# Removing 35 products of zeros between the own chunk's attention and the last router (two AdaLN layers, 8 cores)

## Chip, cores and metric

One Trainium2 chip, all 8 of its NeuronCores. The cores run the same program and do not wait for one another; the time of an execution is that of the slowest core, in device microseconds. Cores 0 to 3 are on one die, cores 4 to 7 on the other.

## What is computed

1024 tokens of width 256 go through two layers. Layer 0 is a Mamba mixer (a scan over 1024 tokens with 512 channels and 16 states) and a dense projection with LoRA experts; layer 1 is an mLSTM attention with a gated MLP and a mixture of experts. Both layers modulate their inputs with shift, scale and gate. Cut to the end of layer 1, which the change touches:

```python
x1  = x + (sigmoid(o_pre) * h_norm) @ w_out            # attention's output and its input
h2  = rmsnorm(x1, norm2_w)
att = x1 + (silu(h2 @ w_gate) * (h2 @ w_up)) @ w_down  # MLP, inner width 1024
x   = x + ga * att
h   = layernorm(x) * (1 + cb) + sb
s   = sigmoid(h @ gate_w.T)                            # router: 16 experts, the two best
x   = x + gb * (shared_mlp(h) + sum of 2 experts, weighted)
```

## The kernel before

Every core computes layer 0 for all 1024 tokens, since the scan runs over all of them, and layer 1's keys and values for all tokens too. From there on each core has a chunk of its own, 128 tokens, and works on that alone: attention, output projection, MLP, router, experts. All matmuls of this tail have 128 tokens on one side, so each takes a fraction of a microsecond, and between them stand short operations of VectorE (DVE) and ScalarE (ACT) on one 128x256 tile.

The program is written by hand: each engine has its own list of instructions, run in order, and semaphores tie them together. TensorE's list for the tail, with the line numbers of the profile:

- L1014, L1021, L1024: the sum of weighted keys and values, the own scores times values, the queries times the state. L1024 signals `inter_mm`, and a chain of DVE steps (L2007 to L2023, with a square root on ACT, L1435) makes `ho`, the normalised attention.
- `clear(1)` and four instructions of L1031 put the attention's input `ho1` into bank 1.
- L1034: `ho` transposed (two instructions). ACT copies it to `hoT` (L1437).
- L1040: `hoT` times `wout1`, added to bank 1. ACT copies the sum to `x1` (L1439).
- L1045: `x1` into bank 3, as the start of the MLP's sum. DVE and ACT meanwhile normalise `x1` to `x1n` (L2033 to L2037, root L1441).
- L1049: `x1n` transposed. ACT weights it into `h2T` (L1444).
- L1059: gate and up projection, 64 instructions of 128x128 in f32; ACT's silu and DVE's product come in halves. L1067: the down projection, 16 instructions.
- After it DVE does the residual and the last layernorm (L2046 to L2052, root L1452), while ACT then loads a table (L1453).
- L1074: `xno` transposed. ACT modulates it (L1456). L1079: the router's logits.
- L1088: the experts' two up projections in f16, by batches. The first 72 instructions are issued ahead of `dw_ready`; DVE works out the routing weights at the same time (L2063 to L2069). L1137 transposes them, L1107 spreads them, L1116 is the down projection.

Between these stand calls of `keep_warm(n, b)`. It issues n matmuls of a tile of zeros (`zero16`, bf16) with itself, 128 rows by 512 columns, into PSUM bank b, whose contents nobody reads. They wait for no semaphore and nobody waits for them. In the profile all of them are at L545, the line inside the function. Two like it stand elsewhere and are not touched: at the start of the program, and one ahead of layer 1's keys.

Of the kernel before, what the change touches and what calls it, by code (L numbers as in the profile page):

```python
# [70 lines left out]
def adaln_two_layers(nc, d, out):  # L71
    ctx = ExitStack()
    with ctx:
# [460 lines left out]
        def _(pe):  # L534
# [3 lines left out]
            def clear(b):  # L538
                return mm(ps[:, b, :], zero16[:, 0:P], zero16[:, :], start=True, stop=False)
# [3 lines left out]
            def keep_warm(n, b, alone=True):  # L543
                for _ in range(n):
                    mm(ps[:, b, :], zero16[:, 0:P], zero16[:, :], start=alone, stop=alone)  # L545
# [479 lines left out]
                .then_inc(s["inter_mm"], 1)  # L1025


            keep_warm(13, 4)
            clear(1)
            for k in range(KC):  # L1030
                mm(ps[:, 1, k * P:(k + 1) * P], ho1[:, k, :], ident[:], start=False, stop=False)  # L1031
# [2 lines left out]
                last = nc.tensor.transpose(ps[:, 2, k * P:(k + 1) * P], ho[:].rearrange("p h v -> p (h v)")[:, k * P:(k + 1) * P],  # L1034
                                           ident[:])
            last.then_inc(s["own_T"], 1)
            keep_warm(3, 4)
            pe.wait_ge(s["hoT_out"], 1)
            for k in range(KC):
                last = mm(ps[:, 1, 0:D], hoT[:, k, :], wout1[:, k, :], start=False, stop=k == KC - 1)  # L1040
            last.then_inc(s["x1_mm"], 1)
            keep_warm(5, 4)

            pe.wait_ge(s["x1_sb"], 1)
            mm(ps[:, 3, 0:D], ident[:], x1[:], start=True, stop=False)  # L1045
            keep_warm(2, 4)
            pe.wait_ge(s["x1n_ready"], 1)
            for k in range(KC):
                last = nc.tensor.transpose(ps[:, 2, D + k * P:D + (k + 1) * P], x1n[:, k * P:(k + 1) * P], ident[:])  # L1049
            last.then_inc(s["own_T"], 1)  # L1050
            keep_warm(4, 4)

            pe.wait_ge(s["ld_gateup"], 32)
            pe.wait_ge(s["h2_ready"], KC)
# [13 lines left out]
            last.then_inc(s["down2_mm"], 1)  # L1068


            keep_warm(8, 4)
            pe.wait_ge(s["ln4_norm"], 1)
            for k in range(KC):
                last = nc.tensor.transpose(ps[:, 7, k * P:(k + 1) * P], xno[:, k * P:(k + 1) * P], ident[:])  # L1074
# [1123 lines left out]
```

## Time and profile before

| | |
|---|---|
| runs | 363.30, 363.36, 362.92 us; median 363.3 |
| profiled execution | 363.01 us |
| its slowest core (3), first to last instruction | 361.0 us |
| spans of all cores | 356.4 to 361.0 us |
| PE (matmul) busy on core 3 | 328.9 us, 91% |
| mean granted clock of TensorE on core 3 | 0.972 |

The span runs from a core's first instruction to its last; the 2.0 us between 361.0 and 363.01 lie around it. "Clock" is the share of TensorE's full 2.4 GHz that was granted; the rows know 1.00 and 0.50 (1.2 GHz), and a mean over a stretch lies between them where the clock changed in it.

### The profile page before, as it was taken

To read this page: it belongs to the slowest core of one execution; us is meant where nothing else is said; L and a number is where in the kernel's file an instruction comes from. 1 tells how busy PE (TensorE), PEld (TensorE's weight loads), DVE (VectorE), ACT (ScalarE), POOL (GpSimd) and SP (SyncE) were. 2 spreads that over 40 slices of the span, in tenths; PEclk is the share of its full clock that TensorE was granted. 3 is DMA by queue.
4 is the path that set the end of the run, shared out by engine and by line. 5 is a ranking of instruction groups with operands and counts; after the bars stand their busy time and mean duration, and the time that the engine had idled before them with its cause. 6 is when DMAs were issued, how large, how long until landed. Compare 5 with 4: busy or idle time off the path is not lost.

```text
span 361.0 us, 5890 instructions; the slowest of 8 cores (356.4 to 361.0 us)
## 1 busy us (share of the span) xinstructions
PE 328.9 (91%) x2235; PEld 260.6 (72%) x2235; DVE 270.7 (75%) x439; ACT 236.4 (65%) x392; POOL 183.8 (51%) x102
## 2 busy tenths in 40 slices
PE   8899999999989899898799999799879969999795
PEld 3546469988778688796699998687657535677684
DVE  0598469999999999999869799544488558633674
ACT  3684778999999999989959996133155533033321
POOL 1131492999999999799759789400000003000133
PEclk9999999999999999999969999999899977999999
DMA  5806005112021221621551110008994000000000
GB/s 88 280 3 176 1 0 120 46 45 61 29 60 58 63 56 35 232 60 29 127 106 31 59 31 0 2 4 243 331 336 161 0 1 0 2 0 0 2 2 15
DMA packets 11115, 26.11 MB, mean 72 GB/s; under 512 B 2608, under 2 KB 3248, under 8 KB 10320
## 3 DMA queue, kind: packets, MB, share of 16 engines
q1 hardware_dynamic: 10944, 25.72, 24.8%
q8 instruction: 17, 0.28, 0.3%
q14 instruction: 10, 0.08, 0.1%
q10 hardware_dynamic: 144, 0.03, 0.0%
HBM read 25.55 MB, written 0.20 MB: 71 GB/s over the span
## 4 chain that ended last, share of the span: by engine, by line
PE 57%; ACT 19%; DVE 12%; issue 5%; POOL 3%; DMA 3%; SPq 0%; POOLq 0%; DVEq 0%; ACTq 0%
ACT sw L1300 7%; ACT dA_ring L1289 7%; PE ps L723 7%; PE ps L747 7%; DVE st_ring L1758 4%; PE ps L921 4%; PE ps L591 3%; PE ps L762 3%; DMA wcol<-in_wcol_dram 3%; POOL st_ring L1563 2%; PE ps L873 2%; PE ps L721 2%; PE ps L1059 2%; PE ps L550 2%; PE ps L640 2%
## 5 line engine op out<-in xcount | busy, mean ns | idle before, releaser
L1556 POOL TENSOR_TENSOR st_ring<-st_ring,cbc 128x2048 f32<-128x2048 f32 x30 | 136.8, 4562 | 19.0 <-DVE st_ring L1758 14.1
L1300 ACT ACTIVATE sw<-uT,bct 128x512 f32<-128x512 f32 x120 | 85.3, 711 | 9.3 <-PE ps L723 7.5
L1289 ACT ACTIVATE dA_ring<-dt_,aneg 128x512 f32<-128x512 f32 x128 | 90.3, 710 | 0.0
L1758 DVE TENSOR_TENSOR_SCAN st_ring<-dA_ring,carry,ps 128x512 f32<-128x512 f32 x64 | 78.4, 1268 | 7.7 <-PE ps L723 4.0
L723 PE MATMUL ps<-ident,sw 128*128 128x128 f32 x480 | 74.6, 279 | 7.8 <-DVE st_ring L1758 4.8
L1758 DVE TENSOR_TENSOR_SCAN st_ring<-dA_ring,ps 128x512 f32<-128x512 f32 x64 | 74.5, 1206 | 4.2 <-ACT dA_ring L1289 2.4
L747 PE MATMUL ps<-ident,st_ring 128*128 128x128 f32 x512 | 75.5, 277 | 1.1 <-POOL st_ring L1563 1.1
L747 PEld LDWEIGHTS ps<-ident,st_ring 128*128 128x128 f32 x512 | 61.3, 145 | 6.2 <-issue 4.2
L723 PEld LDWEIGHTS ps<-ident,sw 128*128 128x128 f32 x480 | 56.0, 144 | 13.4 <-ACT sw L1300 7.8
L1592 POOL TENSOR_TENSOR ks<-kk,wkt 128x512 f32<-128x512 f32 x2 | 2.6, 1321 | 57.3 <-ACT wkt L1426 57.3
L1601 POOL TENSOR_TENSOR g<-hT,g 128x512 f16<-128x512 f32 (+2 forms) x7 | 7.4, 1054 | 47.4 <-DVE g L2089 47.4
L545 PE MATMUL ps<-zero 128*128 128x512 bf16 x78 | 20.8, 414 | 1.5 <-POOL eps L1482 1.5
L1711 DVE SCALAR_TENSOR_TENSOR hc<-ps,small,hc 128x511 f32<-128x511 f32 (+2 forms) x24 | 17.7, 746 | 1.2 <-POOL hc L1508 0.7
L545 PEld LDWEIGHTS ps<-zero 128*128 128x128 bf16 x78 | 8.1, 106 | 10.8 <-issue 3.1
L598 PE MATMUL ps<-wmix,hT 128*128 128x512 f32 x32 | 15.4, 602 | 0.0
L591 PE MATMUL ps<-hT,wmix 128*128 128x512 f32 x32 | 14.7, 598 | 0.6 <-DVE hT L1668 0.4
L762 PE MATMUL ps<-wo,hc 128*128 128x256 f32 x64 | 15.1, 382 | 0.1
L1621 DVE BATCH_NORM_STATS2 st<-x 128x6 f32<-128x256 f32 x24 | 8.5, 414 | 8.6 <-DMA x<-in_x_dram 8.4
L1088 PE MATMUL ps<-h,w 128*128 128x128 f16 x200 | 12.8, 219 | 0.4
L1465 ACT ACTIVATE hT<-ps 128x512 f32<-128x512 f32 (+2 forms) x7 | 3.8, 551 | 13.9 <-PE ps L1107 13.8
L762 PEld LDWEIGHTS ps<-wo,hc 128*128 128x128 f32 x64 | 11.6, 190 | 1.7 <-issue 0.3
L921 PE MATMUL ps<-wkvif,hT 128*128 128x400 f32 x32 | 11.9, 509 | 1.0 <-ACT hT L1370 1.0
(330 smaller groups left out, 505.8 us busy)
## 6 DMA issues: line engine op xcount, KB each, us to landing
cbc<-c_rows SPq DMA_DIRECT2D x32, 256.0 KB, 3.4
w<-in_w_dram SPq DMA_DIRECT2D x3, 1600.0 KB, 22.7
wmix<-in_win_dram SPq DMA_DIRECT2D x2, 512.0 KB, 7.9
wg<-in_wg_dram SPq DMA_DIRECT2D x1, 1024.0 KB, 9.8
wu<-in_wu_dram SPq DMA_DIRECT2D x1, 1024.0 KB, 12.8
wd<-in_wd_dram SPq DMA_DIRECT2D x1, 1024.0 KB, 15.3
dt_<-in_wcol_dram SPq DMA_DIRECT2D x1, 768.0 KB, 7.6
uT<-in_wcol_dram SPq DMA_DIRECT2D x1, 768.0 KB, 9.1
```

The lines of the kernel that those rows point to most:

```text
L545: mm(ps[:, b, :], zero16[:, 0:P], zero16[:, :], start=alone, stop=alone)
L591: last = mm(ps[:, b, :], win[:, k, j * P:(j + 1) * P], hT[:, k, th * HT:(th + 1) * HT], start=k == 0, stop=k == KC - 1)
L598: last = mm(ps[:, b, :], hT[:, k, c * P:(c + 1) * P], win[:, k, E:], start=k == 0, stop=k == KC - 1)
L723: last = nc.tensor.transpose(dst, sw[:, k % 2, c, j * P:(j + 1) * P], ident[:])
L747: last = mm(ps[:, c, j * P:(j + 1) * P], st_ring[:, k % RING, j, c * P:(c + 1) * P], ident[:], start=False, stop=k % NS == NS - 1 and j == ...
L762: last = mm(ps[:, b, (c % 2) * D:(c % 2 + 1) * D], hc[:, j, c * P:(c + 1) * P], wo0[:, j, :], start=j == 0, stop=j == EC - 1)
L921: last = mm(ps[:, b, 0:n], h[:, k], w[:, k, :], start=k == 0, stop=k == KC - 1)
L1289: A(dA_ring[:, i % (2 * EC), :], dt_[:, j, half(th)], ACT.Exp, scale=aneg[:, n, j:j + 1])\
L1300: ins = A(sw[:, k % 2, c, :], uT[:, th * HC + c, :], ACT.Copy, scale=bct[:, th * HC + c, n:n + 1])
L1556: tt(states, states, over(cbc[:, k % RING, :].unsqueeze(1), [P, EC, HT]), ALU.mult).then_inc(s["cmul_done"], 1)
L1711: last = V.scalar_tensor_tensor(out_, ps[:, b, 0:HT - n], small0[:, j, k:k + 1], out_, ALU.mult, ALU.add)
L1758: V.tensor_tensor_scan(st_ring[:, r, j, :], dA_ring[:, i % (2 * EC), :], ps[:, 4 + i % 3, :], first, ALU.mult, ALU.add).then_inc(s["scan_d ...
```

## The change

Six calls of `keep_warm` are removed, with 13, 3, 5, 2, 4 and 8 matmuls. Nothing else is edited: no wait, no bank, no order of other work.

```diff
-            keep_warm(13, 4)
             clear(1)
             for k in range(KC):
                 mm(ps[:, 1, k * P:(k + 1) * P], ho1[:, k, :], ident[:], start=False, stop=False)
...
             last.then_inc(s["own_T"], 1)
-            keep_warm(3, 4)
             pe.wait_ge(s["hoT_out"], 1)
             for k in range(KC):
                 last = mm(ps[:, 1, 0:D], hoT[:, k, :], wout1[:, k, :], start=False, stop=k == KC - 1)
             last.then_inc(s["x1_mm"], 1)
-            keep_warm(5, 4)
 
             pe.wait_ge(s["x1_sb"], 1)
             mm(ps[:, 3, 0:D], ident[:], x1[:], start=True, stop=False)
-            keep_warm(2, 4)
             pe.wait_ge(s["x1n_ready"], 1)
...
             last.then_inc(s["own_T"], 1)
-            keep_warm(4, 4)
...
             last.then_inc(s["down2_mm"], 1)
 
 
-            keep_warm(8, 4)
             pe.wait_ge(s["ln4_norm"], 1)
```

## Rows read from the trace of the kernel before

**Rows 1.** The cores: span, mean granted clock.
```profile
core 0: 360.6 us, clock 0.972
core 1: 356.4 us, clock 0.979
core 3: 361.0 us, clock 0.972
```

**Rows 2.** Core 3, the chain that ended last: start us, us, what.
```profile
315.13 0.65 PE ps L545 x3
...
319.47 0.86 PE ps L545 x4
320.33 7.33 PE ps L1059 x64
327.65 3.47 PE ps L1067 x16
```

**Rows 3.** Core 3, the removed matmuls from 285 us on, by line.
```profile
L545 PE MATMUL ps<-zero 128*128 128x512 bf16 x35 | 8.5, 379 | 0.0
```

**Rows 4.** Core 3, timeline of the tail: start us, us, engine.
```profile
309.82 0.69 PE L1024 MATMUL ps<-sbd,qT 128*128 128x264 f32 x2
310.35 2.97 PE L545 MATMUL ps<-zero 128*128 128x512 bf16 x13
...
314.69 0.44 PE L1034 MATMUL ps<-ident,ho 128*128 128x128 f32 x2 [0.71 <-DVE ho L2023]
...
315.61 1.12 PE L1040 MATMUL ps<-wout,hoT 128*128 128x256 f32 x4
...
317.65 0.59 PE L1045 MATMUL ps<-x,ident 128*128 128x256 f32 x2
...
319.03 0.44 PE L1049 MATMUL ps<-ident,x1n 128*128 128x128 f32 x2 [0.36 <-DVE x1n L2037]
...
330.95 1.89 PE L545 MATMUL ps<-zero 128*128 128x512 bf16 x8
333.74 0.44 PE L1074 MATMUL ps<-ident,xno 128*128 128x128 f32 x2 [0.90 <-DVE xno L2052]
335.30 0.59 PE L1079 MATMUL ps<-wg,hT 128*128 128x16 f32 x4 [1.13 <-ACT hT L1456]
336.00 4.19 PE L1088 MATMUL ps<-h,w 128*128 128x128 f16 x72
...
342.29 0.62 PE L1107 MATMUL ps<-dwp,selx 96*128 96x128 bf16 x8 [0.71 <-DVE dwp L1698]
```

**Rows 5.** Core 3, what hands over beside the removed matmuls, timeline.
```profile
315.16 0.38 ACT L1437 ACTIVATE hoT<-ps 128x256 f32<-128x256 f32 x1 [1.30 <-PE ps L1034]
315.60 0.73 PEld L1040 LDWEIGHTS ps<-wout,hoT 128*128 128x128 f32 x4 [0.32 <-ACT hoT L1437]
319.50 0.62 ACT L1444 ACTIVATE h2T<-ps,small 128x128 f32<-128x128 f32 x2 [1.11 <-PE ps L1049]
320.24 0.86 PEld L1059 LDWEIGHTS ps<-h2T,wg 128*128 128x128 f32 x7 [0.41 <-issue]
333.06 1.28 ACT L1453 ACT_TABLE_LOAD   x1
```

**Rows 6.** Core 3, stretches: length, busy us (count) of PE, PEld, DVE, ACT, POOL, granted clock, DMA.
```profile
289.70:293.00 3.30, 0.44 (x2) 0.20 (x2) 1.40 (x7) 2.63 (x7) 0.00 (x0) 0.99 0.00 0
293.00:299.80 6.80, 6.58 (x16) 3.37 (x16) 3.88 (x13) 0.16 (x1) 0.00 (x0) 0.50 0.00 1
303.20:306.60 3.40, 3.40 (x10) 2.54 (x9) 3.27 (x6) 2.51 (x3) 0.00 (x0) 0.50 0.00 0
180.40:187.10 6.70, 6.70 (x34) 6.70 (x34) 3.84 (x3) 2.54 (x5) 4.11 (x1) 0.50 0.65 120
310.50:320.30 9.80, 8.73 (x44) 4.60 (x41) 7.35 (x20) 2.14 (x7) 0.00 (x0) 1.00 0.01 2
```

**Rows 7.** Core 2, the same view.
```profile
289.10:306.20 17.10, 16.77 (x34) 8.67 (x35) 11.36 (x24) 3.02 (x5) 2.72 (x3) 0.50 0.00 0
```

**Rows 8.** Core 3, four transposes at either clock, timeline.
```profile
179.69 0.60 PE L723 MATMUL ps<-ident,sw 128*128 128x128 f32 x4
...
181.56 1.06 PE L723 MATMUL ps<-ident,sw 128*128 128x128 f32 x4
```

**Rows 9.** Core 1, two stretches around the last router.
```profile
327.70:331.10 3.40, 1.62 (x17) 1.32 (x18) 1.59 (x6) 2.60 (x5) 0.00 (x0) 1.00 0.00 0
331.10:334.50 3.40, 3.40 (x36) 3.40 (x34) 2.85 (x18) 1.31 (x2) 0.00 (x0) 0.51 0.02 5
```

**Rows 10.** Core 1, timeline of the same place.
```profile
329.81 0.59 PE L1079 MATMUL ps<-wg,hT 128*128 128x16 f32 x4 [1.12 <-ACT hT L1456]
330.50 5.82 PE L1088 MATMUL ps<-h,w 128*128 128x128 f16 x72
...
337.70 0.62 PE L1107 MATMUL ps<-dwp,selx 96*128 96x128 bf16 x8 [0.38 <-DVE dwp L1698]
```

## Prediction, made before the changed kernel ran

> **What bounds the kernel now.** I read the cores first. Core 3 ends last with 361.0 us, core 0 is 0.4 us behind it, and core 1 is 4.6 us shorter [rows 1]. Each core's end is its own, so the time is that of whichever of them is latest. The profiled execution took 363.01 us, 2.0 us more than core 3's span, and lies 0.3 us under the median of the runs, 363.3.
>
> Then I followed the chain that ended last through the tail. From 310.5 us on it alternates: a few matmuls, a handful of DVE and ACT steps of 0.2 to 0.4 us, a few matmuls again. Only the MLP is a long piece of TensorE alone, 7.33 us in L1059 and 3.47 us in L1067 [rows 2]. The removed matmuls, 35 of them, are busy for 8.5 us [rows 3]. The chain books two groups of them, 0.65 and 0.86 us, 1.51 us in all [rows 2]; the other four groups are not on it.
>
> Last I read the timeline and the granted clock. Between 310.50 and 320.30 us TensorE is busy for 8.73 of 9.80 us and has its full clock [rows 6]. What the reader is to see is what it would be busy with if L545 were gone: after L1024 (until 310.5) and the six instructions of `clear(1)` and L1031, some 0.9 us, there is nothing until L1034 at 314.69, then 0.44, 1.12, 0.59 and 0.44 us of work, 2.6 us in all, until the MLP starts at 320.3 [rows 4]. That is a stretch of 8.9 us with 2.6 us of work, and its first 3.3 us are empty. Between the end of L1067 at 331.1 and L1088 at 336.00 there are 0.44 and 0.59 us in 4.9 us [rows 2, 4].
>
> **The change, part by part.**
>
> *What is taken off the path.* The chain puts two groups at 1.51 us, but the timeline shows who is late. `hoT` is written by ACT until 315.16 + 0.38 = 315.54, and L1040 loads its weights at 315.60; `h2T` is written until 319.50 + 0.62 = 320.12, and L1059 loads at 320.24 [rows 5]. So the filler stood in for a wait that was there anyway, and its removal gives between 0 and 0.06 + 0.12 = 0.18 us. I take 0, since a handover from ACT to TensorE costs some hundredths itself. The other four groups end ahead of DVE results: TensorE is idle 0.71, 0.36 and 0.90 us before L1034, L1049 and L1074 [rows 4]. Removing them gives nothing.
>
> *What the clock does.* Core 3 shows four low stretches; I use three. After 289.70 to 293.00, with 0.44 us of work in 3.30, the clock was 0.50 (1.2 GHz) for 6.8 us. The one from 303.20 lasted 3.4 us and the one from 180.40 lasted 6.7 us, although TensorE was busy all through both of them [rows 6]. The best witness is core 1: ahead of its router, after the eight filler matmuls, it was busy for 1.62 of 3.40 us, and from 331.1 us on the clock was at 0.51 [rows 9]. The change makes the stretch of 8.9 us with 2.6 us of work (29%), and one of 4.9 us with 1.03 us (21%). Both are emptier than core 1's 48%. So I expect the clock to fall in both places on every core, and to come back only once the MLP, or L1088, has run densely for a while.
>
> The rule that speaks against this: the Trainium skill, "TensorE: Matmul & The Clock Gate", section "What's actually happening", ties the return to half rate to a window in which the engine was idle. Read strictly, with an idle piece of 3.3 us at most and short work after it, it could leave the clock up, and the sum would be 363.3 in place of what follows. Core 1's row, where the clock fell after a stretch 48% busy, speaks for the fall.
>
> *The price at half clock.* Four transposes of 128x128 take 0.60 us at full clock and 1.06 us at half [rows 8], 0.11 us more for each. So dense matmuls at half clock lose half a microsecond per microsecond of low clock.
>
> *Term 1, small matmuls in the first stretch.* If the clock falls before L1034, its two transposes and the two of L1049 lose 0.22 us each, and L1040, four of 256 columns or eight times 128, loses 0.85 us. All of them are on the chain; L1045 has DVE's 1.4 us beside it as cover and costs nothing. Bounds: 0 (the clock falls just before the MLP) and 1.3 us. The 3.3 us before L1034 are the emptiest piece, so the fall will be early more often than late: I take 0.8 us.
>
> *Term 2, the MLP.* L1059 and L1067 are dense and all on the chain. Low stretches lasted 3.4, 6.7 and 6.8 us [rows 6], and the MLP's share of one depends on when it fell. At the least I count 2.2 us inside it, which costs 1.1 us; at the most 5.6 us, 2.8 us. I take 4.0 us, which costs 2.0 us.
>
> *Term 3, router and experts.* Core 1 gives this price directly. Its L1088 x72 took 5.82 us against 4.19, and from L1079 to L1107 it took 337.70 - 329.81 = 7.89 us against 342.29 - 335.30 = 6.99 on core 3, 0.90 us more [rows 4, 10]. The difference between 1.63 and 0.90 is the 0.71 us that core 3's TensorE waits for DVE's `dwp` before L1107 [rows 4]: the routing weights cover the first 0.7 us of any loss. If the low stretch is longer than core 1's or L1079 is in it too (four weight loads and products, up to 0.4 us, ahead of the whole DVE chain), the price rises to 2.3 us; if it mostly lies in the gap, it is 0.4 us. L1074 costs nothing: its 0.44 us end at 334.18, ACT's table load ends at 333.06 + 1.28 = 334.34 [rows 4, 5], which hides 0.16 of the 0.22 us. I take 1.5 us, above core 1, since without the eight filler matmuls the fall is earlier.
>
> *Sum.* 0.8 + 2.0 + 1.5 = 4.3 us. On the profiled execution's own time that is 363.0 + 4.3 = 367.3; on the median 363.3 + 4.3 = 367.6 us. The bounds together are 1.5 and 6.4 us, 364.8 and 369.7. The slowest cores, 0 and 3, had no fall in the tail before, so they pay in full; core 1, which had one, is 4.6 us shorter and does not set the time. Nothing else is queued differently: the removed matmuls hold no semaphore and bank 4 is restarted by L1059.
>
> **The rivals.** "Within 0.2%" here is 0.7 us, about what a measurement of this kernel can tell from no change.
>
> *One place only (0.11).* The clock falls at one of the two places, or the low stretch lies almost wholly in the gap at the other. For it speaks that the moment of the fall differs between cores (293.0 on core 3, 331.1 on core 1). Then 1.1 to 2.0 us remain of the sum: about 365.0. Against it: the latest of eight cores counts, and each would have to be lucky.
>
> *The clock stays up (0.04).* Only a really idle stretch lowers it, and the gaps are cut by small work. This is also the case in which the change does not do what it could; the rule of "TensorE: Matmul & The Clock Gate" named above leads here. Time: 363.3 less 0 to 0.18, so 363.2. Core 1's fall speaks against it.
>
> *Faster (0.02).* The chain is right and my reading of the handovers is wrong: L545's 0.65 and 0.86 us at 315.13 and 319.47 are a queue that L1040 and L1059 stand in. The full price would be 1.5 us: 361.8. It decides if the low clock costs under 0.8 us together. Against it are the ACT ends at 315.54 and 320.12, 0.06 and 0.12 us before the loads.
>
> *The clock does not come back (0.04).* Core 2 stayed at 0.50 for 17.1 us, from 289.10 to 306.20, while busy for 16.77 us of it [rows 7]. If f32 work of this kind can't raise it, the whole of L1059 and L1067 runs at half: 10.8 us for term 2 in place of 2.0, some 376 us. Against it: the stretch from 180.40, with f32 transposes and products of one column, ended after 6.7 us [rows 6], and the MLP is denser than that.
>
> *The forecast (0.79).* Both places, 367.6 us, its own range 365.5 to 369.7.
>
> **Numbers.** The forecast's and "one place" cases are slower by over 0.7 us, as is the last rival: 0.94. Within 0.7 us: 0.04. Faster: 0.02. The range must leave out no more than 2 in 10: it runs from 365.0, in the middle of "one place", to 369.5, close under the upper bound of the sum.
>
> **What would show it.** In the changed profile: granted clock 0.50 for several microseconds between about 313 and 327 us on core 3 and again around 337 to 342; the step from L1034 to L1040's end longer by up to 1.1 us; L1059 x64 at 8.4 to 10 us in place of 7.33; L1088 x72 at 5.5 us or more in place of 4.19, and no wait for `dwp` before L1107; DVE's and ACT's steps between them unchanged to 0.02 us; L1040 and L1059 starting within 0.1 us of ACT's end as now. The prediction is wrong if the clock reads 1.00 from 310 us to the start of the MLP's matmuls, or if a low stretch there ends before they start.

## The result, and the profile after

The kernel without the 35 products took 368.29 us (median of 4 runs, 367.64 to 369.33) against 363.33 us: ratio 1.0137, 95% interval 1.0102 to 1.0171, so 5.0 us slower. The forecast was 367.6 us, range 365.0 to 369.5.

Four of the eight cores of the profiled execution (368.35 us); it is core 5 that ends last now:

```profile
core 1: 366.1 us, clock 0.942
core 2: 360.3 us, clock 0.960
core 3: 365.0 us, clock 0.946
core 5: 366.6 us, clock 0.942
```

Every core's mean clock is lower than any in [rows 1], on both dies alike. Six cores end between 365.0 and 366.6 us; cores 2 and 6 at 360.3. The line numbers after the removed lines are 1 to 6 lower: L1033 is L1034 of before, L1038 L1040, L1045 L1049, L1054 L1059, L1062 L1067, L1068 L1074, L1073 L1079, L1082 L1088 and L1101 L1107.

Core 5, timeline of TensorE in the tail:

```profile
314.25 0.69 PE L1033 MATMUL ps<-ident,ho 128*128 128x128 f32 x2 [3.51 <-DVE ho L2017]
315.41 2.07 PE L1038 MATMUL ps<-wout,hoT 128*128 128x256 f32 x4 [0.47 <-ACT hoT L1431]
...
319.79 0.69 PE L1045 MATMUL ps<-ident,x1n 128*128 128x128 f32 x2 [0.61 <-DVE x1n L2031]
321.29 3.75 PE L1054 MATMUL ps<-h2T,wg 128*128 128x128 f32 x16 [0.81 <-ACT h2T L1438]
324.83 3.19 PE L1054 MATMUL ps<-h2T,wu 128*128 128x128 f32 x16
327.86 1.95 PE L1054 MATMUL ps<-h2T,wg 128*128 128x128 f32 x16
...
331.43 3.62 PE L1062 MATMUL ps<-wd,xn 128*128 128x256 f32 x16
337.68 0.69 PE L1068 MATMUL ps<-ident,xno 128*128 128x128 f32 x2 [2.63 <-DVE xno L2046]
339.36 1.01 PE L1073 MATMUL ps<-wg,hT 128*128 128x16 f32 x4 [0.99 <-ACT hT L1450]
340.21 6.21 PE L1082 MATMUL ps<-h,w 128*128 128x128 f16 x72
...
347.80 0.62 PE L1101 MATMUL ps<-dwp,selx 96*128 96x128 bf16 x8 [0.38 <-DVE dwp L1692]
```

The same core by stretches (length, busy of PE, PEld, DVE, ACT, POOL, then the granted clock):

```profile
313.80:327.40 13.60, 10.78 (x39) 8.39 (x40) 4.11 (x10) 3.58 (x7) 0.00 (x0) 0.50 0.00 1
331.40:334.40 3.00, 3.00 (x16) 2.66 (x16) 0.69 (x1) 0.34 (x1) 0.00 (x0) 1.00 0.00 0
337.70:344.50 6.80, 5.81 (x47) 5.44 (x48) 4.01 (x21) 3.35 (x6) 0.00 (x0) 0.50 0.01 2
```

What to see: in front of L1033 TensorE now idles 3.51 us, and the clock is at half right after, for 13.6 us, until 6.1 us into the MLP. L1054 runs in four groups of 16. The first two take 3.54 and 3.03 us from their start to the next group's, the last two 1.79 and 1.78; before, all four took 1.78 to 1.86 (core 3). A second low stretch of 6.8 us lies over the router. Against core 3 of before [rows 4], start to start, with L1059's first start there at 320.27:

| step | before | after | more |
|---|---|---|---|
| L1034 to L1049 | 319.03 - 314.69 = 4.34 | 319.79 - 314.25 = 5.54 | 1.20 |
| L1049 to L1059 | 1.24 | 321.29 - 319.79 = 1.50 | 0.26 |
| L1059 to L1067, the MLP | 327.49 - 320.27 = 7.22 | 331.43 - 321.29 = 10.14 | 2.92 |
| L1067 to L1107, router | 342.29 - 327.49 = 14.80 | 347.80 - 331.43 = 16.37 | 1.57 |

That is 5.95 us. Core 5 reaches this tail 0.44 us earlier than core 3 did (314.25 against 314.69), and the span grew by 5.6 us; 0.1 us is left to the rest.

The eight cores do not pay the same. From L1034 to L1107 they took 27.60 to 28.52 us before and take 31.03 to 33.55 us now. The two steps ahead of the MLP cost 1.4 to 1.5 us more on every core, but the MLP costs 1.35 to 2.93. It costs least on core 6, whose clock fell at 310.2 us and was back 2.8 us into its MLP. Core 6, a stretch, then timeline:

```profile
310.20:320.40 10.20, 7.42 (x23) 5.04 (x24) 4.07 (x10) 2.97 (x6) 0.00 (x0) 0.50 0.01 2
```

```profile
317.64 3.37 PE L1054 MATMUL ps<-h2T,wg 128*128 128x128 f32 x16 [0.81 <-ACT h2T L1438]
...
326.21 3.62 PE L1062 MATMUL ps<-wd,xn 128*128 128x256 f32 x16
```

The rival "faster" disputes two handovers, and this shows them (core 5, timeline of ACT and of weight loads):

```profile
314.97 0.39 ACT L1431 ACTIVATE hoT<-ps 128x256 f32<-128x256 f32 x1 [1.54 <-PE ps L1033]
315.41 1.35 PEld L1038 LDWEIGHTS ps<-wout,hoT 128*128 128x128 f32 x4 [0.88 <-ACT hoT L1431]
320.51 0.63 ACT L1438 ACTIVATE h2T<-ps,small 128x128 f32<-128x128 f32 x2 [1.36 <-PE ps L1045]
321.26 3.48 PEld L1054 LDWEIGHTS ps<-h2T,wg 128*128 128x128 f32 x16 [1.18 <-issue]
```

The loads start 0.05 and 0.12 us after ACT's end, as with the products in between (0.06 and 0.12, [rows 5]). So the 1.51 us that the chain booked on the products [rows 2] were time in which TensorE would have waited anyway; experiment 3 tests this at full clock.

In a few executions of the first four experiments below and in many of the later ones, those of the kernel before included, pairs of cores show a mean clock of 0.79 to 0.92, so cores under 0.93 are left out of the mean spans, and an execution with such a core does not count for the times (the lowest clock in the changed kernel's own runs is 0.938).

### The profile page after: what moved, and what is told of

The parts are those of the page before. It is cut to its first block, busy times and chain, and to the rows that moved or that the text cites. A ratio compares the mean times of both kernels' runs of the same rounds, so it can differ in the third digit from the quotient of the medians.

```text
span 366.6 us, 5820 instructions; the slowest of 8 cores (360.3 to 366.6 us)
## 1 busy us (share of the span) xinstructions
PE 328.8 (90%) x2200; PEld 262.0 (71%) x2200; DVE 270.7 (74%) x439; ACT 237.0 (65%) x392; POOL 183.9 (50%) x102
## 4 chain that ended last, share of the span: by engine, by line
PE 63%; ACT 16%; DVE 11%; issue 5%; POOL 3%; POOLq 0%; DVEq 0%; ACTq 0%
PE ps L723 7%; PE ps L747 7%; ACT sw L1294 6%; ACT dA_ring L1283 6%; DVE st_ring L1752 5%; PE ps L921 3%; PE ps L591 3%; PE ps L762 3%; PE ps L1082 3%; PE ps L545 3%; PE ps L1054 3%; POOL st_ring L1557 2%; PE ps L721 2%; PE ps L598 2%; PE ps L640 2%
## 5 line engine op out<-in xcount | busy, mean ns | idle before, releaser
L747 PE MATMUL ps<-ident,st_ring 128*128 128x128 f32 x512 | 74.6, 275 | 1.1 <-POOL st_ring L1557 1.1
L747 PEld LDWEIGHTS ps<-ident,st_ring 128*128 128x128 f32 x512 | 60.4, 144 | 6.2 <-issue 4.2
L1082 PE MATMUL ps<-h,w 128*128 128x128 f16 x200 | 14.8, 238 | 0.1
L1082 PEld LDWEIGHTS ps<-h,w 128*128 128x128 bf16 x200 | 13.9, 109 | 0.5 <-ACT hT L1459 0.4
L545 PE MATMUL ps<-zero 128*128 128x512 bf16 x43 | 12.4, 448 | 1.5 <-POOL eps L1476 1.5
```

Source lines behind the costliest of these rows:

```text
L747: last = mm(ps[:, c, j * P:(j + 1) * P], st_ring[:, k % RING, j, c * P:(c + 1) * P], ident[:], start=False, stop=k % NS == NS - 1 and j == ...
L1082: last = mm(ps[:, b + r, q * P:(q + 1) * P], w[:, k, ic * P:(ic + 1) * P], h16[:, part, k, :], start=(k == 0 and part == 0), stop=(k == KC ...
```

## Experiments

A time is the slowest of eight cores, and each core's clock falls at its own moment. So beside the ratios the mean span of a kernel's single cores is given, over all its executions, less the cores named above. For the kernel before it is 358.8 us (222 spans, experiments 1 to 4), 359.0 (72) and 358.8 (56) on three chips; for the changed kernel it is 363.5 (32), 4.5 to 4.7 us more. Each experiment is compared with the kernel before on its own chip.

**1. Only the eight products before the router put back.**

```diff
             last.then_inc(s["down2_mm"], 1)
+            keep_warm(8, 4)
```

> Of the six groups only the eight products before the last router are put back. Theory (the clock is the whole cost, and the two places add up): the first place keeps its loss of about 4.4 us in the slowest core (after's core 5: 1.2 us from L1033 to L1045 and 3.2 us from L1045 to the down projection), the router's 1.4 to 1.5 us mostly go: 366.5 to 367.2 us, ratio about 1.010. The step from the down projection's first matmul to the router's logits stays 7.8 us, and the 72 matmuls of the experts' up projections take 4.2 us on cores with no fall there. Rival (the loss is one thing, a clock that is low from the attention on; eight products late in the tail give nothing back): 368.3 us, as with all removed.

Measured: 367.30 us, ratio 1.0117 (1.0083 to 1.0150); mean span 363.0, 4.2 us more than before. The first place kept its loss on every core, 13.7 us of low clock on each. The router's place came back fully on one core of eight only. Core 0, then core 1, timeline:

```profile
340.66 0.59 PE L1079 MATMUL ps<-wg,hT 128*128 128x16 f32 x4 [1.12 <-ACT hT L1456]
341.35 5.82 PE L1088 MATMUL ps<-h,w 128*128 128x128 f16 x72
...
348.55 0.62 PE L1107 MATMUL ps<-dwp,selx 96*128 96x128 bf16 x8 [0.38 <-DVE dwp L1698]
```

```profile
338.88 0.59 PE L1079 MATMUL ps<-wg,hT 128*128 128x16 f32 x4 [1.13 <-ACT hT L1456]
339.58 4.19 PE L1088 MATMUL ps<-h,w 128*128 128x128 f16 x72
345.87 0.62 PE L1107 MATMUL ps<-dwp,selx 96*128 96x128 bf16 x8 [0.71 <-DVE dwp L1698]
```

From L1079 to L1107 it is 7.89 us on seven cores and 6.99 on core 1. So the eight products shorten the low stretch at the router to 3.4 us (6.8 on six cores without them), but do not prevent it; the 1.57 us go down to 0.90. That is why the ratio is above the 1.010 that was expected. The ratio alone does not rule out the rival that the eight give nothing back, since its interval overlaps that of the changed kernel; the steps at the router do.

**2. Only those eight removed.**

```diff
             last.then_inc(s["down2_mm"], 1)
-            keep_warm(8, 4)
```

> The five groups of the first place (13, 3, 5, 2, 4) are kept, only the eight before the router are removed. Theory: the first place is as before, MLP 7.2 us from first matmul to the down projection; the router's place costs 1.4 to 1.5 us on every core, less where it cost 0.9 before: 364.7 to 365.0 us, ratio about 1.004. Rival (the removal at the router is covered by the wait for the routing weights, 0.7 us, and the fall there is as in cores 1, 4 and 5 before): at most 363.8 us, ratio under 1.0015.

Measured: 365.40 us, ratio 1.0035 (1.0012 to 1.0058), mean span 359.8, 1.0 us more. Core 4, timeline:

```profile
319.48 2.02 PE L1059 MATMUL ps<-h2T,wg 128*128 128x128 f32 x16
...
326.69 3.62 PE L1067 MATMUL ps<-wd,xn 128*128 128x256 f32 x16
334.51 1.00 PE L1079 MATMUL ps<-wg,hT 128*128 128x16 f32 x4 [1.04 <-ACT hT L1456]
335.35 6.37 PE L1088 MATMUL ps<-h,w 128*128 128x128 f16 x72
343.10 0.62 PE L1107 MATMUL ps<-dwp,selx 96*128 96x128 bf16 x8 [0.38 <-DVE dwp L1698]
```

The MLP takes its old 7.21 us, the router's place 343.10 - 326.69 = 16.41 us, 1.61 more; on all eight cores it takes 16.13 to 16.46 us and has 6.8 us of low clock. The rival, a fall as on cores 1, 4 and 5 before (15.70 us there), falls by these steps and by the median; the interval of the ratio just reaches under its cap of 1.0015. Places one and two give 1.17% and 0.35%, both together 1.37%: within the intervals they add up.

**3. Only the two groups that the chain booked removed (3 and 4).**

```diff
             last.then_inc(s["own_T"], 1)
-            keep_warm(3, 4)
...
             last.then_inc(s["own_T"], 1)
-            keep_warm(4, 4)
```

> Only the two groups that the chain of before books (3 products before the output projection, 4 before the MLP; 1.51 us) are removed, 13, 5, 2 and 8 stay. Theory (they stood beside ACT's copies and cost 0 to 0.18 us, the others hold the clock): 363.1 to 363.5 us, clock 1.00 from the attention to the MLP. Rival 1 (the chain read at its word, the products hold the queue): 361.8 us. Rival 2 (these groups are needed for the clock too): the clock falls between 316 and 321 us on some cores, 364.5 us or more.

Measured: 362.91 us, ratio 0.9990 (0.9972 to 1.0009), mean span 358.9. Core 2, timeline:

```profile
315.81 0.44 PE L1034 MATMUL ps<-ident,ho 128*128 128x128 f32 x2 [0.71 <-DVE ho L2023]
316.73 1.13 PE L1040 MATMUL ps<-wout,hoT 128*128 128x256 f32 x4 [0.47 <-ACT hoT L1437]
...
320.16 0.44 PE L1049 MATMUL ps<-ident,x1n 128*128 128x128 f32 x2 [0.36 <-DVE x1n L2037]
321.40 2.02 PE L1059 MATMUL ps<-h2T,wg 128*128 128x128 f32 x16 [0.81 <-ACT h2T L1444]
```

L1034 to L1040 is 0.92 us and L1049 to L1059 1.24, both to the hundredth as with the products, and no core's clock fell between 310 and 330 us. The seven products neither cost nor, with the other 28 in place, serve. The rival "faster" of the prediction, which needs 1.5 us or a ratio of 0.996, is closed.

**4. Of the first place only the 13 kept; the eight at the router stay.**

```diff
-            keep_warm(3, 4)
...
-            keep_warm(5, 4)
...
-            keep_warm(2, 4)
...
-            keep_warm(4, 4)
```

> Of the first place only the 13 products right after the attention's last matmul are kept, 3, 5, 2 and 4 are removed; the eight before the router stay. So the empty piece of 3.3 us is filled, and from 314.7 us to the MLP at 320.3 stand 2.6 us of real matmuls in 5.6 us. Theory by which thin activity is enough to lose the clock: it falls on most cores between 316 and 321 us, late, so the output projection is at full clock but the MLP pays up to its 3.2 us: 365.5 to 366.5 us. Rival (only the really empty piece loses the clock, the short work after it is enough to hold it): 363.3 us, clock 1.00 through the MLP.

Measured: 364.97 us, ratio 1.0043 (1.0023 to 1.0063), mean span 361.3, 2.5 us more than before. Here nothing is idle for long, and yet the clock fell on all eight cores, between 314.5 and 322.2 us. Core 4, stretches, then timeline:

```profile
315.80:321.40 5.60, 2.71 (x11) 1.41 (x11) 3.66 (x9) 1.82 (x6) 0.00 (x0) 1.00 0.00 0
322.20:325.60 3.40, 3.40 (x18) 3.40 (x18) 0.00 (x0) 0.95 (x2) 0.00 (x0) 0.50 0.00 0
```

```profile
320.15 0.44 PE L1049 MATMUL ps<-ident,x1n 128*128 128x128 f32 x2 [1.13 <-DVE x1n L2037]
321.40 3.05 PE L1059 MATMUL ps<-h2T,wg 128*128 128x128 f32 x16 [0.81 <-ACT h2T L1444]
324.24 2.60 PE L1059 MATMUL ps<-h2T,wu 128*128 128x128 f32 x16
```

The longest idle piece is 1.13 us, and on this core the half clock begins 0.8 us inside the MLP, when TensorE is dense again. So it was on five cores; on the other three the fall came up to 3.0 us ahead of the MLP. I read this as a late answer of the clock to the thin stretch before. The output projection ran at full clock (0.91 or 0.92 us from L1034 to L1040 on every core), and the MLP lost 1.6 us and not 3.2, since the low stretch was 3.4 us here and not 13.6; the expected 365.5 to 366.5 us had too much of it. All eight cores fell at the router too, where three did before, so a part of the 2.5 us lies there.

**5. Only the 13 removed** (twice, on two chips).

```diff
-            keep_warm(13, 4)
             clear(1)
```

> Only the 13 products after the attention's last matmul are removed; 3, 5, 2, 4 and 8 stay. TensorE is empty for 3.3 us ahead of L1034 and full from there on. Theory (the empty piece lets the clock fall, the later groups bring it back before the MLP on most cores): L1034 and the output projection lose up to 1.2 us, the MLP 0 to 1.5 us: 363.8 to 365.0 us. Rival (the later groups are enough to hold or regain it in time, the 13 are idle weight): 363.3 us, no low clock between 312 and 327 us.

> The same kernel as in the run with only the 13 products removed, whose executions but one showed pairs of cores at a much lower clock. Its profile says: in every core the clock is at half from before L1034, it is back before the MLP (L1049 to the down projection 8.41 to 8.46 us, as before), but the 3 products ahead of the output projection now take 1.28 us at half clock and hold it back: L1034 to L1040 1.76 us in place of 0.92. Theory: 0.25 (transposes) + 0.6 (those 3 products) + 0.55 (output projection), and the router's fall on more cores: 364.5 to 365.3 us. Rival (the early pieces are covered by DVE's chain): 363.6 us or less.

Measured: mean spans 361.1 (28 spans) and 360.7 (46), 2.1 and 1.9 us more than before. For the time itself only one execution counts, 365.76 us against a median of 363.61 for the kernel before; it is above the 363.8 to 365.0 us that were expected first. The clock fell ahead of L1034 on every counted core, so the rival (the later groups hold the clock) falls. Core 1 of the second run, timeline:

```profile
313.11 0.69 PE L1034 MATMUL ps<-ident,ho 128*128 128x128 f32 x2 [3.51 <-DVE ho L2023]
313.59 1.49 PE L545 MATMUL ps<-zero 128*128 128x512 bf16 x3
314.87 1.91 PE L1040 MATMUL ps<-wout,hoT 128*128 128x256 f32 x4
316.58 2.15 PE L545 MATMUL ps<-zero 128*128 128x512 bf16 x5
...
319.43 0.38 PE L1049 MATMUL ps<-ident,x1n 128*128 128x128 f32 x2
...
327.84 3.62 PE L1067 MATMUL ps<-wd,xn 128*128 128x256 f32 x16
```

At half clock the products do stand in the queue: three of them take 1.28 us from start to start instead of 0.65, and L1040 comes 1.76 us after L1034, later than with no products at all (1.16). L1034 to L1049 is 6.32 us, 1.98 over before, where the fully bare kernel had 1.20. In return the MLP is untouched, 8.41 us from L1049 to L1067 (before 8.46): the low stretches that began here were over after 3.4 or 6.8 us on every counted core, and those of the fully bare kernel, which began at the same place, after 10.2 or 13.7. A part of the loss lies at the router, where 11 of the 14 counted cores of the two profiles fell and three of eight did before.

**6. Products added where the clock fell before the tail.** The first fall of before lies ahead of the scores [rows 6]. 8 and 4 products go into the two waits there.

```diff
+            keep_warm(8, 0)
             pe.wait_ge(s["q_sb"], 1)
...
+            keep_warm(4, 0)
             pe.wait_ge(s["fold_ready"], 1)
```

> All six groups are kept and products are added in the two waits where the clock of before falls first, at 287 to 293 us: 8 ahead of the wait for the own queries (1.93 us idle), 4 ahead of the wait for the summed forget gates (1.17 us idle). Theory (the clock is the price everywhere in this tail): the 6.8 us at half clock from 293 us on go, and the scores and the state's matmuls gain 1.5 to 3 us; a later fall near 303 us may stay: 360.5 to 362.3 us, ratio about 0.994. Rival (the stretch at 293 us is covered by DVE's chain, or the clock falls anyway a little later): within 0.2% of before.

Measured: ratio 0.9942 (0.9903 to 0.9981), four executions at 360.89 to 361.92 us; mean span 356.2, 2.8 us less; ratio and times are as expected. On four cores no clock fell there at all. Core 4, stretches:

```profile
286.00:292.00 6.00, 4.75 (x21) 2.50 (x21) 4.86 (x19) 0.93 (x5) 0.00 (x0) 1.00 0.01 1
292.00:300.00 8.00, 7.84 (x36) 5.21 (x35) 7.79 (x13) 2.91 (x5) 2.72 (x3) 1.00 0.00 0
```

The other four still fell between 296 and 299 us, and they are the slow ones (359.6 us the longest). Six of the eight fell at the router, where three did before.

**7. More products at the router** (11 for 8, and 4 ahead of L1079's wait), twice.

```diff
-            keep_warm(8, 4)
+            keep_warm(11, 4)
...
+            keep_warm(4, 4)
             pe.wait_ge(s["ln4_h"], KC)
```

> All six groups are kept, the last with 11 in place of 8, and 4 more ahead of the wait for the modulated last norm, so the gap before the router is full on every core. Theory: no core loses its clock there; the 0.9 us go only on the cores that had fallen (1, 4 and 5 in the profile of before), which are rarely the slowest: 363.0 to 363.3 us. Rival (the added products delay the transposes or the logits): L1074 or L1079 starts later than ACT's or DVE's end by over 0.2 us, 363.6 us or more.

> The same kernel as the one with 11 and 4 products at the router, most of whose executions were disturbed. Theory: no fall between 325 and 345 us on any core, but the slowest cores of before had none there either: 362.7 to 363.3 us, within 0.2% of before. Rival (the added products delay transposes or logits): 363.6 us or more.

Measured: one execution counts in each, 362.34 and 362.32 us; mean spans 359.0 (38) and 358.2 (42), 0 and 0.6 us less than before. No counted core of the two profiles fell at the router: all ten take 14.72 to 14.74 us from L1067 to L1107, where before five cores took 14.80 and three 15.70 (both to 0.01). So the steps show the gain of 0.9 us on the cores that would have fallen and no delay; in the time it is not settled.

**8. Both additions**, twice.

```diff
+            keep_warm(8, 0)
             pe.wait_ge(s["q_sb"], 1)
...
+            keep_warm(4, 0)
             pe.wait_ge(s["fold_ready"], 1)
...
-            keep_warm(8, 4)
+            keep_warm(11, 4)
...
+            keep_warm(4, 4)
             pe.wait_ge(s["ln4_h"], KC)
```

> Both additions together: 8 and 4 before the scores, 11 and 4 at the router. Theory: the two gains add up, and since the cores' starts of the tail come nearer to each other, the router's 0.9 us count more: 360.0 to 361.8 us, ratio about 0.992. Rival: as e6's rival, within 0.2% of before.

> The same kernel as the one with products added before the scores and at the router, all of whose executions were disturbed; its undisturbed cores had spans of 351.5 to 360.2 us. Theory: the slowest undisturbed core decides, 360 us of span: 361.5 to 362.2 us, ratio about 0.994, as with the first addition alone, because the slowest cores are those whose clock falls near 298 us, and they had no fall at the router. Rival (the two gains add up): 360.8 us or less.

Measured: no execution of the first run counts (its 373.70 us and the ratio of 1.0321 are those of left-out cores); of the second two do, 360.72 and 361.61 us. Mean spans 355.4 (26) and 355.5 (38), 3.6 and 3.3 us less than before. Per core the two gains add up and a little more (2.8 and 0 to 0.6), which fits the six cores instead of three that fell at the router in experiment 6. In the time they hardly do, because the slowest core is one that fell near 298 us and had nothing to gain at the router. The profiled execution of the second run, two of its cores:

```profile
core 2: 358.9 us, clock 0.976
core 4: 351.6 us, clock 0.999
```

**9. The head's 8 and 4 added, the tail's 3 and 4 removed.**

```diff
+            keep_warm(8, 0)
             pe.wait_ge(s["q_sb"], 1)
...
+            keep_warm(4, 0)
             pe.wait_ge(s["fold_ready"], 1)
...
-            keep_warm(3, 4)
...
-            keep_warm(4, 4)
```

> The 8 and 4 products ahead of the scores are added, and the two groups that the chain books (3 and 4 in the tail) are removed, 40 products in place of 35. Theory (the place counts, not the number; the 3 and 4 did nothing): as with all six groups kept, 361.5 to 362.2 us, ratio about 0.994. Rival (with the head quicker, the groups of 3 and 4 are needed to hold the clock): a low clock between 310 and 322 us on some cores, 363 us or more.

Measured: no execution counts, so there is no time. Mean span 357.0 (42), 1.8 us less than before; no counted core of the profile has a low clock between 310 and 322 us. The direction holds; experiment 6 gained 2.8 us, on another chip, and whether the 1.0 us between them mean anything stays open.

## Why the prediction was right, point by point

The time fell into the range, and the mechanism was the forecast one: nothing off the path, a clock that falls in both places. But two of the three terms came out above their own upper bounds, and the total is nearer to the forecast than they are.

- **What the removal gives: 0 to 0.18 us, taken as 0.** Right: experiment 3 shows 0.00 and 0.00 us at the two handovers. Where the large groups stood, the wait grew by what they had filled: before L1034 it is 3.51 us for 0.71, before L1074 2.63 for 0.90.
- **The clock falls in both places.** Right, on all eight cores. Experiments 1 and 2 separate the places, and experiment 6 turns it round: where products were added and the clock stayed up, the kernel became faster than before.
- **Term 1, 0.8 us, bounds 0 and 1.3.** Too small: 1.20 + 0.26 = 1.46 us. The 0.8 us stood for falls that come early or late; all eight came before L1034, six between 312.1 and 313.8 us and two earlier still, so each core paid in full. The bound was short too: the four L1040 lost 0.95 us and not 0.85, the transposes 0.25 for each pair and not 0.22.
- **Term 2, 2.0 us, bounds 1.1 and 2.8.** This is the term that missed by most: 2.92 us. I priced it with low stretches of 3.4 to 6.8 us; this one lasted 13.6. 17.1 us stood in [rows 7] and I used it only for the far rival. On core 5 it reached from before L1034 over all the thin work into the MLP, and 6.1 us of it lay there. Experiment 5 bears out that the thin work lengthened it: with products there, low stretches from the same start ended after 3.4 or 6.8 us. But work that keeps TensorE busy did not always end one, as the 17.1 us of [rows 7] with 16.77 busy show, so what does end it stays open.
- **Term 3, 1.5 us.** Right: 1.57 in the profile (0.63 to 1.57 over the eight cores, against core 3 of before), 1.61 in experiment 2. One detail missed: no wait for `dwp` was to be left before L1107, and 0.38 us stayed, as on core 1 before. The transpose of the routing weights is queued behind the 72 matmuls, so DVE's `dwp` is late with them. Only 0.33 of the 0.71 us that were to cover the loss was wait that went; the other half came out of DVE's own steps, as L1107 now starts 1.55 us behind those transposes and not 2.24.
- **The sum.** 5.95 us on the path against 4.3. The profiled time rose by 5.3 us (363.01 to 368.35) and not by 5.95, because the slowest core of after entered the tail 0.44 us earlier and 0.25 us less lay around its span (1.75 us for 2.0). Neither was forecast, so that the median missed by only 0.7 us is in part luck; terms 1 and 2 together were 1.6 us too small.
- **The rule weighed against it.** The Trainium skill, "TensorE: Matmul & The Clock Gate", "What's actually happening", ties half rate to an idle window. Experiment 4's rows, a fall after a stretch with no idle piece over 1.13 us, decide against a strict reading: the trace does not agree with it.
- **What low clock costs.** Of 13.6 us at half clock 1.46 + 2.92 = 4.4 us were lost on the path. The Trainium skill, "TensorE: Matmul & The Clock Gate", "Terms", estimates the penalty at half rate as the low time times one half, which would be 6.8 us here. The trace has less, because DVE's and ACT's steps between the matmuls take as long at either TensorE clock (ACT's copy to `hoT` 0.38 and 0.39 us): the 7.5 us before the MLP cost 1.46, the 6.1 us inside it 2.92.

## What to carry to other kernels

A chain of short matmuls between VectorE and ScalarE steps pays twice if TensorE is left thin: in its own small matmuls and in the next dense block, whose first microseconds ran at half clock here (6.1 us in the slowest core). Work that nobody waits for is worth its place in such gaps when it ends before the result it stands ahead of; the chain of waits may book it as path though it costs nothing, so compare the neighbour's end with the next load. Fill from the first gap on: products that were issued once the clock had fallen took twice as long (experiment 5: three in 1.28 us for 0.65) and then did hold up the queue.

## What the runs showed of the hardware

- The clock fell behind a stretch with 2.71 us of matmuls in 5.6 us and no idle piece over 1.13 us, on five of eight cores only once dense work had begun again. It then stayed low for 3.4 us on seven cores and 6.8 on one (experiment 4), and for 10.2 us on one core and 13.7 on seven where a thin stretch still lay ahead (the changed kernel).
- The same program spreads by 6.3 us over the cores of one execution (360.3 to 366.6), and its low stretches do not begin at the same place of the program on each. Before, the fall at the router cost 0.9 us on cores 1, 4 and 5, whose spans were 356.4 to 357.2 us, so it did not show in the time of 363.01 at all.
